# Two expert stages as streams of blocks over both token halves, and the last expert stage, feed-forward stage and attention opening in one stream

## The chip, the cores and the metric

The kernel runs on the 8 NeuronCores of one Trainium2 chip, each core on four of the 32 sequences (4 x 256 tokens of 128 features). On a core five engines run beside each other, each with its own queue of instructions, and wait for each other by semaphores: TensorE (PE: matrix products; its weight loads are shown as PEld), VectorE (DVE), ScalarE (ACT), GpSimd (POOL) and SyncE (SP, which issues DMAs). The metric is the device time in microseconds of the slowest core.

## The reference, cut to what matters

Twelve layers follow each other on x; the last six count here.

```python
    x = x + 0.5 * _L2_ffn_ref(_layernorm(x, axis=-1), L2_ffn_Wr, L2_ffn_Wg, L2_ffn_Wu, L2_ffn_Wd, L2_ffn_Sg, L2_ffn_Su, L2_ffn_Sd)
    x = x + _L2_attn_ref(_layernorm(x, axis=-1), L2_attn_W_qkv)
    x = x + 0.5 * _L2_ffn_ref(_layernorm(x, axis=-1), L2_ffn_Wr, L2_ffn_Wg, L2_ffn_Wu, L2_ffn_Wd, L2_ffn_Sg, L2_ffn_Su, L2_ffn_Sd)
    x = x + 0.5 * _L3_ffn_ref(_layernorm(x, axis=-1), L3_ffn_w_gate, L3_ffn_w_up, L3_ffn_w_down)
    x = x + _L3_attn_ref(_layernorm(x, axis=-1), L3_attn_w_qkv, L3_attn_b_qkv, L3_attn_w_out, L3_attn_b_out)
    x = x + 0.5 * _L3_ffn_ref(_layernorm(x, axis=-1), L3_ffn_w_gate, L3_ffn_w_up, L3_ffn_w_down)
```

The expert layer (`_L2_ffn_ref`) has 16 routed experts of hidden size 64, two of them chosen per token, and one shared expert of size 128:

```python
        shared = jax.nn.silu(xf @ Sg) * (xf @ Su) @ Sd
        probs = jax.nn.softmax(xf @ Wr, axis=-1)
        topk_p, topk_i = jax.lax.top_k(probs, K)
        ...
            y = jax.nn.silu(xf @ wg) * (xf @ wu) @ wd
            return (acc + y * c[:, None], None)
```

The plain layer (`_L3_ffn_ref`) is a gated product of hidden size 384. The last attention divides two score matrices, `attn_num / attn_denom`, of rotated and unrotated features (elu + 1) of 16 heads.

## The kernel before, in words

The layers are stages, written one after the other; the order on each engine is the order of the code. A stage is one block of instruction streams, and at its end all engines meet in a barrier (the rows at L186). x (8 tiles of 128 tokens) stays in SBUF. Feed-forward stages take the tokens in two halves of 4 tiles (`turn(t, nxt)`, t = 0, 1). Stages 6 and 8 are `ffn2`, 7 is `att2`, 9 and 11 are `ffn3`, 10 is `att3`.

**An expert stage** (`ffn2`) treats the 16 routed experts in eight pairs, j = 0 to 7, and the shared expert as ninth pair, j = 8. For a pair TensorE makes in `pair(t, j)` three products of 512 columns: the pick (L1101: each token's weight for the two experts, spread over their 2 x 64 hidden rows), gate (L1104) and up (L1105). ScalarE makes the tanh (L1055) and copies the pick (L1060); VectorE makes gate (L999) and up (L1001), GpSimd multiplies by the pick (L1041). The down product, `down(t, j)` (L1086), adds into one bank over all nine pairs, two pairs later. The shared pair has no pick and needs no GpSimd. At the end of a half VectorE adds the bank to x (L1022).

Beside half 0 runs the routing of half 1: norm statistics (`norm_stats`, L337 to L347) after gate 0, GpSimd's power (L374), normalising (`norm_apply`, L359) after gate 1, transposes on TensorE and a copy into `ffn_xT`, logits (L549); then on VectorE, in class `Route2`, the steps `shift`, `first`, `second`, `split` (the weights as three bf16 parts, L589 to L599); the transposes of these weights on TensorE (`turn_weights`, L604), and their cast into wT (`weights_in`, L609). The same for half 0 runs at the end of the stage ahead: `opens` names the class whose steps 0 to 7 (`tensor`, `scalar`, `vector`) that stage runs in its last turn as `side`.

```python
                    for j in range(NP):
                        pair(t, j)
                        if j >= 2:
                            down(t, j - 2)
    ...
                    down(t, NP - 2)
                    down(t, NP - 1)
```

**The last attention** (`att3`) takes one sequence (2 tiles) per turn and works in eight pairs of heads. Its opening: transposes and projection (L2219), ScalarE's relu and exponential (L2142 to L2148), features on VectorE (L1938), the swap product (L2224) and rotation, then each of the two feature kinds cut into three bf16 parts (`round_first`, `cut_rest`, `round_second`, `cut_last`). SyncE writes the parts to DRAM (`write`, L2100) and reads them back as rows of q and k (`read`, six DMAs for one kind and half of the heads, L2114 and L2116). With the rows TensorE makes denominators and numerators (L2236); ScalarE inverts a denominator by logarithm and exponential (L2175, L2179), VectorE makes the miss (L2003, L2000) and the first weight (L2014, L2011). A table load (L2200) stands at the head of ScalarE's queue in this stage.

Of the kernel before, what the change touches and what calls it, by code (L numbers as in the profile page):

```python
# [28 lines left out]
STAGES = [1] + list(range(3, 12))  # L29
# [90 lines left out]
def network(nc, ins, out):  # L120
# [4 lines left out]
    with ctx:  # L125
# [50 lines left out]
        opens = {1: Plain, 2: None, 4: Route1, 5: Route2, 7: Route2, 8: Plain, 10: Plain}  # L176
        for n in STAGES:
            g["hands_on"] = n != STAGES[-1]
            if n == 3:
                spread = ctx.enter_context(ExitStack())  # L180
                g["q_spread"] = spread.enter_context(nc.sbuf_tensor("q_spread", [P, HEADS // 2 * S * 4], F32))
                g["prob_spread"] = spread.enter_context(nc.sbuf_tensor("prob_spread", [P, 4 * 13 * WIN], F32))
# [225 lines left out]
def turn_next(pe, g, ln, ps, signal):  # L408
# [4 lines left out]
    last.then_inc(signal.sem, 1)  # L413
# [116 lines left out]
class Route2(Plain):  # L530


    def __init__(self, nc, g, sb, pre):
        super().__init__(nc, g, sb, pre)
        N, E = 4, 16
        self.prob, self.rest, self.key, self.one1, self.one2, self.weight, self.left = (
            sb(pre + n, [P, N, E]) for n in ("prob", "rest", "key", "one1", "one2", "weight", "left"))
# [47 lines left out]
    def split(self, dve, k):  # L585
        parts, rounded, left = self.g["parts"], self.rounded, self.left
        ch = Chain(dve, self.splitting, k)
        dve.wait_ge(self.weight_ready.sem, self.weight_ready.at(k, 1))
# [12 lines left out]
    def turn_weights(self, pe, k):  # L601
        pe.wait_ge(self.was_split.sem, self.was_split.at(k, 1))
# [7 lines left out]

    def tensor(self, pe, ln, step):
# [4 lines left out]
        if step == 7:  # L616
            self.turn_weights(pe, 0)
# [7 lines left out]
    def vector(self, dve, step):  # L625
        if step == 3:
            self.shift(dve, 0)
        if step == 4:
            self.first(dve, 0)
        if step == 5:  # L630
            self.second(dve, 0)
        if step == 6:
            self.split(dve, 0)
        if step == 7:
            self.weights_in(dve, 0, 0)
# [324 lines left out]

def ffn2(nc, g, NB, pre, handed):

    N, E = 4, 16
    NP = E // 2 + 1
    HID = 3
    with ExitStack() as ctx:
        sb = lambda name, shape, dt=F32: ctx.enter_context(nc.sbuf_tensor(name, shape, dt))
        ln = norm_parts(nc, g, sb, pre, N, handed)
        xT, wT, pick = g["ffn_xT"], g["wT"], g["pick"]
# [3 lines left out]
        way, opened, side = Route2(nc, g, sb, pre), g["opened"], opening(nc, g, sb, pre)  # L973
        pair_ps, tanhed, gated, hid_used = (Signal(nc, pre + n, NP) for n in ("pair_ps", "tanhed", "gated", "hid_used"))
        share_ready, hid_ready = Signal(nc, pre + "share_ready", NP - 1), Signal(nc, pre + "hid_ready", NP - 1)
        chain = Signal(nc, pre + "chain", NP)
        added = Signal(nc, pre + "added")
        misc, acc = g["bank"][0], g["bank"][1]
        gb, ub, cb = g["bank"][2:4], g["bank"][4:6], g["bank"][6:8]
        turns = NB * 2 // N  # L980
        if ln["next"] is not None:
            ln["next"]["x_done"] = (added.sem, added.at(turns - 1, 1))

        def use(t):

            return t - 1 if opened else t

        with nc.Block() as block:
            @block.vector
            def _(dve):  # L990
                def turn(t, nxt):
                    ch = Chain(dve, chain, t)
                    for j in range(NP):
                        dve.wait_ge(tanhed.sem, tanhed.at(t, j + 1))

                        if j >= HID:
                            dve.wait_ge(hid_used.sem, hid_used.at(t, j - HID + 1))
                        h = hid[:, j % HID, :]
                        ch.did(dve.scalar_tensor_tensor(out=h, in0=th[:, j % 2, :], scalar=1.0, in1=gb[j % 2][:, :], op0=ALU.add, op1=ALU.mult))  # L999
                        ch.settle()  # L1000
                        dve.tensor_tensor(h, h, ub[j % 2][:, :], ALU.mult).then_inc(gated.sem, 1)  # L1001
                        if j == 0:
                            norm_stats(dve, g, ln, nxt)
                        if j == 1:
                            norm_apply(dve, g, ln, nxt)
                        if nxt is not None:
# [1715 lines left out]
```

## Time and profile before

| | us |
|---|---|
| median of 3 runs | 812.77 |
| lowest, highest | 800.31, 820.49 |
| profiled execution | 798.42 |
| its span (slowest core, 3) | 796.4 |
| spans of the 8 cores | 784.0 to 796.4 |
| mean granted TensorE clock of the cores | 0.903 to 0.917 |

The rows below are of that core and execution. Times count from the start of the span. A clock of 1.0 is 2.4 GHz, 0.5 is 1.2 GHz; a mean in between is a stretch with both.

### The profile page before, as it was taken

The page shows a single profiled execution, that of the slowest core. Times are in us where ns is not written, and L with a number is a line of the kernel's source. Part 1 is how long each engine was busy: PE and PEld are TensorE (multiplying, and loading weights), DVE is VectorE, ACT ScalarE, POOL GpSimd, SP SyncE. Part 2 cuts the span into 40 slices and gives each one's busy share as a digit, 9 for nine tenths or more (in the row PEclk, how much of TensorE's full clock was granted, in tenths as well). Part 3 has the DMA queues.
Part 4 walks back from the last instruction along what each step waited for, and adds up shares of the span by engine and source line. Part 5 has one row for each costly group of instructions (what it writes and reads, how often), then busy time and mean ns, then how long its engine had stood idle before and what let it go on. Part 6 is the DMA issues. An engine that isn't in the chain of part 4 may idle for free. (4 is left out here: it accounts for less than half of the span.)

```text
span 796.4 us, 16618 instructions; the slowest of 8 cores (784.0 to 796.4 us)
## 1 busy us (share of the span) xinstructions
PE 670.7 (84%) x6792; PEld 454.5 (57%) x6792; DVE 466.1 (59%) x1097; ACT 303.5 (38%) x645; POOL 224.8 (28%) x195
## 2 busy tenths in 40 slices
PE   3899999787789898988988898759898459898887
PEld 2676777475477676776764555635465225454444
DVE  6776677545152535353365763446757358987965
ACT  1475666210335353523001322313232348576541
POOL 2313251016110202020001332003241157887550
PEclk9899999968799999998677999869999659899999
DMA  7700000000000000000000000000000143333100
GB/s 181 229 2 2 2 2 3 20 20 1 0 4 2 4 2 3 2 2 2 1 0 1 0 1 0 1 0 1 0 2 1 31 140 93 97 103 114 60 1 27
DMA packets 16235, 23.08 MB, mean 29 GB/s; under 512 B 1776, under 2 KB 12400, under 8 KB 16032
## 3 DMA queue, kind: packets, MB, share of 16 engines
q1 hardware_dynamic: 15104, 21.50, 9.3%
q8 instruction: 54, 0.88, 0.5%
q10 hardware_dynamic: 1056, 0.52, 0.2%
q14 instruction: 21, 0.17, 0.1%
HBM read 18.35 MB, written 3.67 MB: 28 GB/s over the span
## 5 line engine op out<-in xcount | busy, mean ns | idle before, releaser
L2065 POOL TENSOR_TENSOR att_w_fix<-att_miss,att_w 128x512 f32<-128x512 f32 x48 | 65.7, 1382 | 32.0 <-DVE att_w L2011 32.0
L1041 POOL TENSOR_TENSOR ffn_hid<-ffn_hid,ffn_share 128x512 f32<-128x512 f32 x32 | 40.7, 1271 | 113.6 <-DVE ffn_hid L1001 109.3
L1055 ACT ACTIVATE ffn_th<-bank 128x512 f32<-128x512 f32 x36 | 21.6, 599 | 103.7 <-PE bank L1105 103.7
L911 PE MATMUL bank<-wt,ffn_own 128*128 128x128 f32 x256 | 49.8, 362 | 8.1 <-DVE ffn_own L811 8.1
L2236 PE MATMUL bank<-att_q_rows,att_k_rows 72*128 72x256 bf16 x256 | 41.1, 296 | 17.5 <-DVE att_miss L2000 9.0
L1663 ACT ACTIVATE att_prob<-bank,att_low 128x256 f32<-128x256 f32 x128 | 50.2, 476 | 13.9 <-DVE att_low L1512 11.1
L2455 POOL TENSOR_TENSOR att_moved<-att_masked,att_low 128x408 f32<-128x408 f32 x16 | 13.9, 868 | 141.3 <-DVE att_low L2406 141.3
L911 PEld LDWEIGHTS bank<-wt,ffn_own 128*128 128x128 f32 x256 | 44.7, 265 | 15.0 <-DVE ffn_own L811 12.5
L1512 DVE TENSOR_REDUCE att_low<-bank 128x4 f32<-128x1024 f32 x32 | 39.1, 1223 | 23.9 <-PE bank L1754 23.9
L999 DVE SCALAR_TENSOR_TENSOR ffn_hid<-ffn_th,bank 128x512 f32<-128x512 f32 x36 | 24.6, 684 | 44.4 <-ACT ffn_th L1055 44.3
L2272 PE MATMUL bank<-att_w,att_v 128*32 128x256 f32 x256 | 47.4, 409 | 2.1 <-POOL att_w_fix L2065 1.3
L1086 PEld LDWEIGHTS bank<-wd,ffn_hid 128*128 128x128 f32 x288 | 37.2, 192 | 15.9 <-issue 13.4
L2236 PEld LDWEIGHTS bank<-att_q_rows,att_k_rows 72*128 72x128 bf16 x256 | 23.0, 103 | 39.9 <-DVE att_miss L2000 12.4
L2175 ACT ACTIVATE att_inv<-bank 128x512 f32<-128x512 f32 x64 | 34.8, 598 | 18.5 <-PE bank L2236 18.5
L1748 PE MATMUL bank<-att_k,att_q_heads 64*64 64x256 f32 x512 | 40.2, 389 | 1.4 <-DVE att_q_steps L1470 0.8
L2275 PE MATMUL bank<-att_w_fix,att_v 128*32 128x256 f32 x192 | 40.4, 390 | 0.0
L1086 PE MATMUL bank<-wd,ffn_hid 128*128 128x128 f32 x288 | 38.3, 277 | 0.9 <-DVE ffn_hid L1001 0.7
L2589 PE MATMUL bank<-mix,prob_spread 128*102 128x128 f32 x256 | 31.9, 279 | 8.4 <-DVE prob_spread L2426 7.7
L1104 PE MATMUL bank<-ffn_xT,wg 128*128 128x512 f32 x64 | 38.0, 678 | 0.0
L2398 DVE COPY att_v<-bank 102x512 f32<-102x512 f32 x16 | 11.1, 692 | 44.3 <-PE bank L2566 44.3
L2179 ACT ACTIVATE att_inv<-att_inv 128x512 f32<-128x512 f32 x64 | 37.0, 636 | 0.0
L1768 PE MATMUL bank<-const,att_prob 128*128 128x128 f32 x256 | 35.1, 279 | 1.0 <-DVE att_probT L1506 1.0
(362 smaller groups left out, 1467.4 us busy)
## 6 DMA issues: line engine op xcount, KB each, us to landing
att_q_rows<-parts_dram SPq DMA_DIRECT2D x48, 96.0 KB
att_k_rows<-parts_dram SPq DMA_DIRECT2D x48, 96.0 KB
parts_dram<-att_parts SPq DMA_DIRECT2D x8, 384.0 KB, 3.1
wqkv<-in_L_attn_w_qkv_dram SPq DMA_DIRECT2D x1, 1536.0 KB, 11.2
const<-in_const_dram SPq DMA_DIRECT2D x1, 588.0 KB, 4.7
wd<-in_L_ffn_Wd_dram SPq DMA_DIRECT2D x1, 576.0 KB, 7.7
ffn_raw_int<-in_ffn_w_dram SPq DMA_DIRECT2D x1, 576.0 KB, 4.4
x_all<-in_L_attn_x_dram ACTq DMA_DIRECT2D x2, 256.0 KB, 4.5
```

Source lines behind the costliest of these rows:

```text
L911: last = pe.matmul(acc[:, k * P:(k + 1) * P], own[:, e % OWN, k * P:(k + 1) * P], g["wt"][:, WE1 + e, :], start=(e == 0 and k == 0), stop= ...
L1041: pool.tensor_tensor(h, h, share[:, j % 2, :], ALU.mult).then_inc(hid_ready.sem, 1)
L1086: last = pe.matmul(acc[:, k * P:(k + 1) * P], hid[:, j % HID, k * P:(k + 1) * P], g["wd2"][:, j, :], start=(j == 0 and k == 0), stop=(j == ...
L1104: pe.matmul(gb[j % 2][:, :], wg, xT[:, t, :], start=True, stop=True)
L1512: dve.tensor_reduce(low[:, u % 2, :], unit_b[u % 2].rearrange("p half two c -> p (half two) c"), AX.X, ALU.max, negate=True).then_inc(low_ ...
L1663: last = act.activation(prob[:, u % 2, two, half, :], unit_b[u % 2][:, half, two, :], ACT.Exp, bias=low[:, u % 2, 2 * half + two:2 * half ...
L1748: pe.matmul(unit_b[u % 2][cols, half, two, :], q_heads[rows, t % 2, 4 * u + 2 * two + m, :, :].rearrange("p h i -> p (h i)"), k[rows, t % ...
L2065: pool.tensor_tensor(flat(w_fix[:, place % 4]), miss[:, n % 4, :], flat(w[:, n % 6]), ALU.mult).then_inc(w_pool.sem, 1)
L2179: act.activation(inv[:, n % 4, :], inv[:, n % 4, :], ACT.Exp, scale=-1.0).then_inc(inverted.sem, 1)
L2236: last = pe.matmul(banks[e][:, j * S:(j + 1) * S], k_rows[:, kind, 2 * p + e, j * P:(j + 1) * P], q_rows[:, kind, 2 * p + e, :], start=Tru ...
L2272: last = pe.matmul(o_b[32 * grp:32 * grp + 32, 0:S], v[:, t % 2, j, at:at + 32], w[:, (2 * n + e) % 6, j, :], start=(m == 0 and j == 0), s ...
L2275: last = pe.matmul(o_b[32 * grp:32 * grp + 32, 0:S], v[:, t % 2, j, at:at + 32], w_fix[:, by_pool(2 * n + e) % 4, j, :], start=False, stop ...
```

## The change

1. `ffn2` (now stage 6 alone) has no turns: one list of 18 blocks, `expert_blocks()`, in which the shared pair comes first for half 0 and last for half 1. Half 0 is added to x while half 1's blocks run. `hid` gets a fourth buffer.
2. `Route2` no longer transposes and casts half 0's weights in the stage ahead: `turn_weights` and `weights_in` stand in the expert stage itself, ahead of its first block on TensorE, and ahead of gate 1 on VectorE. Its steps on VectorE move back by one, `split` follows `second` at once; `att2` runs the steps at other places of its last two turns.
3. Stages 8 and 9 are gone from the list of stages. `att3` has a first block of streams with 24 blocks, `last_items()`: 13 expert blocks, the three plain pairs of half 0, the other five expert blocks, the three plain pairs of half 1; in between four norms (`norms`) and the opening of attention block 0. The attention's turns are a second block, behind a block end, with the table load at its head.

The diff, cut to its core:

```diff
-STAGES = [1] + list(range(3, 12))
+STAGES = [1, 3, 4, 5, 6, 7, 10, 11]
...
     def turn_weights(self, pe, k):
-        pe.wait_ge(self.was_split.sem, self.was_split.at(k, 1))
+        if k >= 1:
+            pe.wait_ge(self.was_split.sem, self.was_split.at(k - 1, 1))
...
     def vector(self, dve, step):
-        if step == 3:
+        if step == 4:
             self.shift(dve, 0)
-        if step == 4:
+        if step == 5:
             self.first(dve, 0)
-        if step == 5:
+        if step == 6:
             self.second(dve, 0)
-        if step == 6:
-            self.split(dve, 0)
-        if step == 7:
-            self.weights_in(dve, 0, 0)
+            self.split(dve, 0, 1)
...
+def expert_blocks():
...
+    return [(0, j) for j in range(9)] + [(1, j) for j in range(1, 9)] + [(1, 0)]
...
+def last_items():
...
+    blocks = [("experts", half, j) for half, j in expert_blocks()]
+    plain = lambda half: [("plain", half, j) for j in range(3)]
+    return blocks[0:13] + plain(0) + blocks[13:18] + plain(1)
...
+        LAST_R0, LAST_Q0, LAST_R1, LAST_Q1 = 8, 15, 20, 23
...
+                for n in range(len(items)):
+                    if n == 1:
+                        way.weights_in(dve, 0, 0)
+                    gate(n)
+                    if n == 0:
+                        norm_stats(dve, g, norms[0], None, 1)
+                    if n == 1:
+                        norm_apply(dve, g, norms[0], None, 1)
...
+                    if n == LAST_R0 + 1:
+                        add_half(0, LAST_R0, o_b)
+                        norm_stats(dve, g, norms[1], None, 0)
+                    if n == LAST_R0 + 2:
+                        norm_apply(dve, g, norms[1], None, 0)
+                    if n == LAST_Q0 + 1:
+                        add_half(0, LAST_Q0, turned)
+                        norm_stats(dve, g, norms[2], None, 0)
+                    if n == LAST_Q0 + 2:
+                        norm_apply(dve, g, norms[2], None, 0)
+                    if n == LAST_R1:
+                        features(dve, 0)
+                        turn_swapped(dve, 0)
+                        add_half(1, LAST_R1, o_b)
+                        norm_stats(dve, g, norms[3], None, 1)
+                        norm_apply(dve, g, norms[3], None, 1)
+                        cut_rest(dve, 0, 0)
+                        cut_last(dve, 0, 0)
...
+            @block.sync
+            def _(sp):
+                write(sp, 0, 0)
+                read(sp, 0, 0, 0)
+                write(sp, 0, 1)
+                read(sp, 0, 1, 0)
...
+                    if n == LAST_R1:
+                        round_first(act, 0, 0)
+                        linear(act, 1)
+                        exponentials(act, 1)
+                        round_second(act, 0, 0)
+                        plain_in(act, 1)
+                        round_first(act, 0, 1)
+                        round_second(act, 0, 1)
...
+                way.turn_weights(pe, 0)
+                for n in range(len(items)):
+                    if n == LAST_R0 + 4:
+                        turn_next(pe, g, norms[1], turned, plain_ps)
+                    if n == LAST_Q0 + 4:
+                        turn_next(pe, g, norms[2], turned, s["xT_ps"], 2)
+                    if n == LAST_R1 + 1:
+                        down(n - 2)
+                        swap(pe, 0)
+                        down(n - 1)
+                        pe.wait_ge(s["swapped"].sem, 1)
+                        project(pe, 1)
+                        pe.wait_ge(share_ready.sem, shares[-1])
+                        turn_next(pe, g, norms[3], share_b[1], plain_ps)
+                    pair(n)
...
+                denominators(pe, 0, 0)
+                denominators(pe, 0, 1)
+                pe.wait_ge(s["v_ready"].sem, 1)
+                swap(pe, 1)
```

How the instructions stand on the engines. First TensorE at the border from stage 7 to the expert stage behind it, before: the weights' transposes (`parts`) stand ahead of the border (the branches), expert pair 0 behind it.

```order
L604 MATMUL bank<-const,parts 128x128 x4
L1247 UNCONDITIONAL_BRANCH
L1074 UNCONDITIONAL_BRANCH
L1101 MATMUL bank<-wT,pick 128x512
L1104 MATMUL bank<-ffn_xT,wg 128x512
L1105 MATMUL bank<-ffn_xT,wu 128x512
```

And now, TensorE at the same place:

```order
L2215 UNCONDITIONAL_BRANCH
L609 MATMUL bank<-const,parts 128x128 x4
L2253 MATMUL bank<-ffn_xT,sgu 128x512
L2254 MATMUL bank<-ffn_xT,sgu 128x512
L2248 MATMUL bank<-wT,pick 128x512
L2253 MATMUL bank<-ffn_xT,wg 128x512
L2254 MATMUL bank<-ffn_xT,wu 128x512
```

The transposes moved behind the border, and the shared pair (`sgu`) stands between them and the first pick, which needs wT. VectorE at the start of the same stage now (`att_10_hid` is gate and up of a block, `norm` the norm of half 1, L614 the cast into wT):

```order
L2094 SCALAR_TENSOR_TENSOR att_10_hid<-att_10_th,bank 128x512
L2096 TENSOR_TENSOR att_10_hid<-att_10_hid,bank 128x512
L338 BN_STATS att_10_norm_stats<-x_all 128x6 x4
L340 TENSOR_TENSOR att_10_norm_apart<-att_10_norm_stats 128x4
L341 TENSOR_TENSOR att_10_norm_mv<-att_10_norm_stats 128x4
L343 TENSOR_TENSOR att_10_norm_mv<-att_10_norm_apart 128x4
L344 SCALAR_TENSOR_TENSOR att_10_norm_mv<-att_10_norm_mv,eps 128x4
L345 SCALAR_TENSOR_TENSOR att_10_norm_mean<-att_10_norm_apart,att_10_norm_stats 128x4
L348 SCALAR_TENSOR_TENSOR att_10_norm_var<-att_10_norm_mv 128x4
L614 CAST wT<-bank 48x512
L2094 SCALAR_TENSOR_TENSOR att_10_hid<-att_10_th,bank 128x512
```

Before, the cast stood in the stage ahead, and gate 1 came right behind the statistics. Last, TensorE from block 20, the last shared pair, on (`feat` is the swap product, `wqkv` the projection, `wt` with `ffn_xT` the plain pairs of half 1):

```order
L2253 MATMUL bank<-ffn_xT,sgu 128x512
L2254 MATMUL bank<-ffn_xT,sgu 128x512
L2229 MATMUL bank<-wd,att_10_hid 128x128 x8
L2034 MATMUL bank<-att_10_feat,const 128x512
L2229 MATMUL bank<-wd,att_10_hid 128x128 x4
L2029 MATMUL bank<-att_10_xT,wqkv 128x256 x2
L413 MATMUL bank<-const,xn 128x128 x4
L2253 MATMUL bank<-ffn_xT,wt 128x512
L2254 MATMUL bank<-ffn_xT,wt 128x512
```

Before, the swap and the projection stood behind the last down products of stage 9 and a border; now they stand ahead of the plain pairs of half 1.

## Rows read from the trace of the kernel before

**Rows 1.** Windows: stretch, us; busy us per engine (instructions); PEclk, DMA share, GB/s.

```profile
534.40:601.30 66.90, 61.52 (x252) 34.96 (x252) 41.38 (x91) 19.61 (x37) 22.35 (x18) 0.96 0.00 1
620.50:648.20 27.70, 11.96 (x28) 5.97 (x28) 7.68 (x13) 14.55 (x28) 7.12 (x5) 0.52 0.24 75
```

**Rows 2.** Timeline, steady expert blocks in stage 6: start us, busy us, engine, instruction.

```profile
481.66 0.39 PE L1101 MATMUL bank<-wT,pick 48*128 48x512 bf16 x1
...
483.80 1.05 PE L1086 MATMUL bank<-wd,ffn_hid 128*128 128x128 f32 x8
...
484.78 0.39 PE L1101 MATMUL bank<-wT,pick 48*128 48x512 bf16 x1
```

**Rows 3.** Timeline, border from stage 7 to stage 8 and its first blocks.

```profile
531.61 1.11 PE L604 MATMUL bank<-const,parts 128*128 128x128 f32 x4 [6.35 <-DVE parts L599]
532.76 0.68 DVE L609 CAST wT<-bank 48x512 bf16<-48x512 f32 x1 [1.21 <-PE bank L604]
...
534.39 0.58 PE L1101 MATMUL bank<-wT,pick 48*128 48x512 bf16 x1 [1.67 <-PEq L186]
...
538.62 0.60 PE L1101 MATMUL bank<-wT,pick 48*128 48x512 bf16 x1
...
540.07 0.69 DVE L1001 TENSOR_TENSOR ffn_hid<-ffn_hid,bank 128x512 f32<-128x512 f32 x1
...
546.43 0.39 PE L1101 MATMUL bank<-wT,pick 48*128 48x512 bf16 x1
```

**Rows 4.** Timeline and window, half boundary in stage 6.

```profile
457.52 1.84 PE L1104 MATMUL bank<-ffn_xT,sgu 128*128 128x512 f32 x2
...
464.29 0.39 PE L1101 MATMUL bank<-wT,pick 48*128 48x512 bf16 x1
457.50:461.50 4.00, 4.00 (x12) 1.92 (x11) 1.35 (x3) 0.39 (x1) 1.26 (x1) 0.57 0.00 0
```

**Rows 5.** Timeline, half boundary in stage 8.

```profile
565.22 0.66 PE L604 MATMUL bank<-const,parts 128*128 128x128 f32 x4 [2.31 <-DVE parts L599]
...
565.72 1.02 PE L1104 MATMUL bank<-ffn_xT,sgu 128*128 128x512 f32 x2
...
570.82 0.39 PE L1101 MATMUL bank<-wT,pick 48*128 48x512 bf16 x1
```

**Rows 6.** Timeline, addition to x and norm in stage 9.

```profile
610.32 0.69 DVE L1173 TENSOR_TENSOR x_all<-bank,x_all 128x512 f32<-128x512 f32 x1 [1.25 <-PE bank L1216]
...
611.04 0.87 DVE L337 BATCH_NORM_STATS2 ffn_next_stats<-x_all 128x6 f32<-128x128 f32 x4
...
612.81 1.01 POOL L374 TENSOR_TENSOR ffn_next_rstd<-ffn_next_var,power 128x4 f32<-128x4 f32 x1 [8.60 <-DVE ffn_next_var L347]
...
613.99 1.13 DVE L359 SCALAR_TENSOR_TENSOR xn<-x_all,ffn_next_mean,ffn_next_rstd 128x128 f32<-128x128 f32 x4
```

**Rows 7.** Timeline, normalising in stage 8 beside GpSimd's products.

```profile
578.43 2.14 DVE L359 SCALAR_TENSOR_TENSOR xn<-x_all,ffn_next_mean,ffn_next_rstd 128x128 f32<-128x128 f32 x4
```

**Rows 8.** Timeline, first and fourth pick of stage 6.

```profile
426.50 0.37 PE L1101 MATMUL bank<-wT,pick 48*128 48x512 bf16 x1 [2.24 <-PEq L186]
...
438.24 0.39 PE L1101 MATMUL bank<-wT,pick 48*128 48x512 bf16 x1
```

**Rows 9.** Timeline, opening of the last attention.

```profile
620.49 1.28 ACT L2200 ACT_TABLE_LOAD   x1 [4.42 <-PEq L186]
...
630.76 0.40 SPq L2100 DMA_DIRECT2D parts_dram<-att_parts  x1
...
642.39 1.09 ACT L2175 ACTIVATE att_inv<-bank 128x512 f32<-128x512 f32 x2 [2.37 <-PE bank L2236]
...
644.57 0.68 DVE L2003 TENSOR_TENSOR att_miss<-bank,att_inv 128x512 f32<-128x512 f32 x1
...
648.23 1.89 PE L2236 MATMUL bank<-att_q_rows,att_k_rows 72*128 72x256 bf16 x8 [4.18 <-DMA att_k_rows<-parts_dram]
...
649.30 0.69 DVE L2014 TENSOR_TENSOR att_w<-bank,att_inv 128x512 f32<-128x512 f32 x1 [3.46 <-PE bank L2236]
```

More of the change, by code:

```diff
@@ L972, in ffn2 @@
         hid = sb(pre + "hid", [P, HID, N * P])
[L973 to L977, printed above, removed]
+        way, side = Route2(nc, g, sb, pre), opening(nc, g, sb, pre)
+        items = expert_blocks()
+        has_share = [j >= 1 for half, j in items]
+        shares = [sum(has_share[:n]) for n in range(len(items) + 1)]
+        LAST0, LAST1 = 8, 17
+        pair_ps, tanhed, gated, hid_used, share_ready, hid_ready, added = (
+            Signal(nc, pre + n) for n in ("pair_ps", "tanhed", "gated", "hid_used", "share_ready", "hid_ready", "added"))
+        gating = Signal(nc, pre + "gating", len(items))
         misc, acc = g["bank"][0], g["bank"][1]
         gb, ub, cb = g["bank"][2:4], g["bank"][4:6], g["bank"][6:8]
[L980 to L986, printed above, removed]
+        ln["next"]["x_done"] = (added.sem, 1)
         with nc.Block() as block:
@@ L1024, in _, with gate @@
-                dve.nop().then_inc(added.sem, 1)
-                if not opened:
-                    way.shift(dve, 0)
-                    way.first(dve, 0)
-                    way.second(dve, 0)
-                    way.split(dve, 0)
-                    way.weights_in(dve, 0, 0)
-                each_turn(dve, turns, turn)
+                def gate(n):
+                    dve.wait_ge(tanhed.sem, n + 1)
+                    if n >= HID:
+                        dve.wait_ge(hid_used.sem, n - HID + 1)
+                    h = hid[:, n % HID, :]
+                    ch.did(dve.scalar_tensor_tensor(out=h, in0=th[:, n % 2, :], scalar=1.0, in1=gb[n % 2][:, :], op0=ALU.add, op1=ALU.mult))
+                    ch.settle()
+                    dve.tensor_tensor(h, h, ub[n % 2][:, :], ALU.mult).then_inc(gated.sem, 1)
@@ L1133, in ffn3 @@
+                down(LAST1 - 1)
+                down(LAST1)
 def ffn3(nc, g, NB, pre, handed):
@@ L1383, in turn @@
                         project(t + 2)
-                    if nxt is None and side is not None:
-                        for step in range(3):
-                            side.tensor(pe, ln, step)
                     pe.wait_ge(s["v_ready"].sem, s["v_ready"].at(t, 1))
@@ L1982, in add_out, with _ @@
+        with nc.Block() as block:
+            @block.vector
+            def _(dve):
                 def add_out(t):
```

640 lines of the change are left out of this document (375 added, 265 removed).

## The prediction, made before the changed kernel ran

> **What bounds the kernel now.** I read the stages first (busy time by stretch), then the order of work inside the ones that the change touches, then the chain from the last feed-forward stage to the first weights of the last attention. In the second expert stage TensorE is busy 61.5 of 66.9 us at a mean granted clock of 0.96 [rows 1]. In steady state an expert block is TensorE's alone: the pick of a block starts 3.12 us after that of the block before, of which pick, gate and up take 2.14 and the down product of two blocks earlier 0.98 [rows 2]. So inside the streams there is nothing to win but TensorE's idle time. There is much of it in the opening of the last attention: 12.0 of 27.7 us busy, clock 0.52 [rows 1], because one chain runs there: project, features, split, write to DRAM, read back as rows; the first numerators start at 648.23, the first weight at 649.30 [rows 9].
>
> I count from the profiled run: span 796.4, time 798.42 us. It lies near the lowest run shown (800.31) and 14.35 under their median (812.77).
>
> **Where the half boundary goes.** The change's first aim, no drain between halves, is worth little. In stage 8 the shared block's pair starts at 565.72 and the next half's first pick at 570.82, 5.10 us later [rows 5]. The work in between is a pair without pick (2.14 - 0.32 = 1.8) and three down products (2.9), 4.7 in all: 0.4 us is idle. The stream moves two of those down products behind the next half's first picks, and removes the 0.4. It gives that back: the half is added to x after block 9's gate, with the norm's statistics behind it on VectorE (add 0.72, statistics to GpSimd's start 1.77 [rows 6]), so block 10's gate is late and TensorE waits about 1.3 us at block 12. The stage of before has the like after its first gate. I count 0 for it, with 1 either way. The fourth buffer of `hid` buys nothing (in rows 2 TensorE waits for no buffer), and the zeroing of v on GpSimd, now at the stream's start, lies where GpSimd has no work. What stays as it was: the split of the routing weights still stands behind gate 6, and the weights' transposes wait for it 2.3 us [rows 5].
>
> **The start of each stream.** Here the order costs. Before, the routing weights were transposed and cast at the end of the stage ahead, 1.11 and 0.68 [rows 3], and expert pair 0 ran at once. Now the stage opens with the transposes (1.11), then the shared pair; pair 1 needs the cast, and VectorE has the cast behind gate 0 and the norm statistics of half 1. From the stage's first instruction, with the low clock that the first pair has now (534.39 to 538.62, 4.23 with a pick of 0.58 [rows 3]):
> transposes 1.1, shared pair 3.65; then TensorE is idle until gate 0 is done (540.07 + 0.69 - 538.62 = 2.14 [rows 3]), the statistics (1.77 [rows 6]) and the cast (0.68): 4.7 with the signal. Pair 1, at the low clock again after that idle, 4.23; pair 2 follows. Pair 3 stands behind half 1's transposes, which wait for tanh and gate 1 (2.14) and the normalised tokens (2.14 while GpSimd multiplies [rows 7]; 1.13 alone [rows 6]) and 0.3: 4.6 after pair 1's end. Sum: 18.3 us to the fourth block. Before it was 12.04 in stage 8 [rows 3] and 11.74 in stage 6 [rows 8]. If the clock stays up during pair 1, 2.1 less.
>
> The stages start earlier, though. Stage 8: the split ended when the transposes began, 531.6, and a stage border takes 532.76 + 0.68 to 534.39 = 0.95, so the stream starts at 532.55 instead of 534.39: -1.84. In stage 7 the logits now stand ahead of the last attention's transposes and the end of routing behind its last addition to x; no row shows that order, so I put one TensorE group of that place, 1.1, either way. Stage 6: at least the cast (0.68) goes, at most cast and transposes (1.8); the last products before them are not moved, so I take 0.9.
> Stage 6: 18.3 - 11.74 - 0.9 = **+5.7**. Stage 8: 18.3 - 12.04 - 1.84 = **+4.4**.
>
> **From block 8 to the first weight of the attention.** Blocks 3 to 8 keep their order. Before, 565.72 to 649.30, 83.6 us. After, from block 8's pick:
> block 9 at 3.1. From there to the down product of block 20 (call its end T): eight blocks with a pick, 25.0; three plain ones of 2.8, 8.4; the last shared pair 1.8, three down products 2.9, projection and swap of attention block 0 some 0.9 each: 6.5. Two stalls: turn_next ahead of blocks 12 and 19 waits for the chain from a half's last down product: signal 0.2, add 0.72, statistics 1.77, a gate 1.42 in front of the normalising, that itself 2.14, transposes 0.3: 6.6 us, of which TensorE fills 3.1; 3.5 lost each (0.5 of it the transposes). And 1.5 (0 to 3) before the swap, which waits for features behind gate 20. Together 48.4.
> From T to the first weight: add 0.9, statistics 1.8, GpSimd's power 1.1, normalising 1.2, then on VectorE and ScalarE rest, second rounding and last part, 2.0: the write to DRAM is issued at T + 7.0. From that write to the numerators it was 648.23 - 630.76 = 17.5 us, to the first weight 18.5 [rows 9]: two writes, twelve reads, all in turn on SyncE's queue. That gives T + 25.5 by the rows of q and k. But the stage is now cut by a block end, which SyncE reaches after its last read, about T + 22; border 0.95; then ScalarE loads its table (1.28), logarithm and exponential of the first pair (642.39 to 644.57: 2.2) and two misses: T + 27.3 [rows 9]. So this table load, hidden before, now counts. The last three plain blocks and the second projection lie beside the DMA chain and are free; if they run at the low clock they end with it, +1.5. The reads of the second heads' rows move behind the border too; they land about T + 34 and are asked for 10 us after the first weight: free.
> 3.1 + 48.4 + 27.3 = 78.8: **-4.8**.
>
> **The clock.** In stage 6 the same shared pair took 1.84 for its first product against 1.02 in stage 8, the clock of those 4 us was 0.57, and the boundary took 6.77 us instead of 5.10 [rows 4, 5]; both followed the same idle of 2.3 us. So an idle of that length drops the rate to 1.2 GHz sometimes, at 1.7 us each. The stream has two stalls of 3; I count one fall, **+1.7** (0 to 3.4).
> The Trainium skill (page "TensorE: Matmul & The Clock Gate", section "Part 1: The HAM clock gate") says that the half rate is the default and that recent activity alone lifts it. By that rule both stalls drop the clock and the forecast is 1.7 later. Rows 4 agree with it, rows 5 do not.
>
> **Sum:** 5.7 + 4.4 - 4.8 + 1.7 + 0 = **+7.0 us**, 805.4 for a run like the profiled one, 0.9% and within what a measurement of this kernel tells from no change (2%). The level of such runs lies between the profiled one and the median shown; from their middle, 805.6, I give **812.6**.
>
> **Rivals.**
> A. The stream pays for itself: pair 1 at the full clock in both streams (-4.2), no fall at the stalls (-1.7), stage 7's order to the good (-1.1), stage 6 a further 0.9 earlier: 7.0 - 7.9 = -0.9, 804.7. For it: TensorE kept its clock through the 2.3 us of rows 5. Against it: 4.7 us is twice that. Chance 0.20.
> B. The other side, slower by over 2%: TensorE's clock falls in every gap of the streams, four of them beyond what I count (stall at 12 or 19, the split's wait in both stages, the gap before the last plain blocks), and each costs a whole block at half rate, 4.2 + 2.0 against 3.1, so 3.1, and the two halves of stage 6 another such: 7.0 + 5 x 3.1 = +22, 828. It decides from an idle of about 2.3 us on, if that drops the clock always. For it rows 4, against it rows 5 and the 0.96 of rows 1. Chance 0.15.
> C. The change is no stream at the end: if VectorE's chain at block 20 takes longer than I sum, everything behind T moves with it; each us is a us; at 3 us more, 815.6. That lies in the forecast's spread.
> D. Faster by over 2%: the order would have to hide the casts at both starts and the block end; VectorE's order speaks against it. 0.08, for what I do not see.
>
> **How the numbers follow.** Forecast (0 to +14) 0.57, A 0.20, B 0.15, D 0.08. B gives the chance of slower, 0.15, D that of faster, 0.08, the rest 0.77. The range: low end is A's with its bounds on the profiled run's level (798.4 - 1), high end B's; 797 to 827 leaves out D and the tail of B.
>
> **What would show it.** In the profile after: the second pick of either stream some 9.4 us after the stage's first product, released by the cast; a gap on TensorE of 3 us ahead of the transposes at blocks 12 and 19; the table load at the second block's start with the first weight 4 to 5 us behind the border; the write to DRAM about 7 us after block 20's down product. I would be wrong if the second pick comes straight behind the shared pair, if blocks run longer than 3.12, or if rows arrive long after the border.

## The result and the profile after

| series | changed kernel, median us | before, median us | ratio, 95% interval |
|---|---|---|---|
| first (4 runs each) | 825.32 | 806.54 | 1.0158 [1.0080, 1.0237] |
| e1_after_again (10 and 25 runs) | 803.03 | 798.59 | 1.0078 [1.0049, 1.0107] |
| e12_after_third (10 and 13 runs) | 804.15 | 798.96 | 1.0078 [1.0040, 1.0116] |

The change makes the kernel a little slower. The first series said +1.6%; two later ones, with more runs, both say +0.8%, which is 6.2 us. Two executions of the first series (837 and 872 us) had several cores at a much lower clock and count in its median, not in its ratio. The three medians lie in the range of the prediction (797 to 827).

The first series is not explained by the order of work alone. Its profile (813.29 us, span 811.5) lists the cores so:

```profile
core 3: 789.0 us, clock 0.924
...
core 6: 811.5 us, clock 0.882
```

The stretch that differs is the last attention's loop, whose code the change leaves alone. The windows of 80 us in that loop, core 3 and then core 6 (stretch; busy us of PE, PEld, DVE, ACT, POOL; PEclk; DMA share; GB/s):

```profile
650.00:730.00 80.00, 73.03 (x496) 38.67 (x496) 70.06 (x117) 54.57 (x109) 65.63 (x53) 0.93 0.34 104
```
```profile
655.00:735.00 80.00, 75.30 (x445) 38.60 (x446) 64.87 (x109) 49.75 (x99) 61.77 (x49) 0.77 0.33 97
```

TensorE is busy longer and gets less done (445 against 496 matrix products): a lower granted clock, on cores 0, 1, 6 and 7, for which the loop takes 133 to 135 us where it takes 123 on the others. The 0.77 is no mean of 1.0 and 0.5 alone: the windows 670 to 680 and 710 to 720 of core 6, with TensorE busy throughout, both show 0.81, neither 1.0 nor 0.5. Of the cores that count in the ratios, 6 of 24 in the first series had a mean clock under 0.895, and none of 144 in the two later ones. So I read the change itself from the series of e12.

**Where the time went.** From the traces, medians of the eight cores in us. The first mark is the logits of the opening ahead of stage 6; "9th block" is the first product of the ninth block of the half (shared before, block 8 after). In a stream the shared pair, which has no pick, is the first block; "second pick" and "fourth pick", here and in the prediction, are those of the second and fourth block:

```
stretch                              before  after(e1) after(e12)  forecast of the difference
logits -> 4th pick of stage 6          25.4    29.9      29.9        +5.7
-> 9th block                           19.3    19.4      19.4         0
-> first product of stage 7            38.0    36.7      36.7         0 (1 either way)
-> 4th pick of the last expert stage   51.0    53.8      54.4        +4.4
-> 9th block                           19.3    19.4      19.4         0
-> first weight of the attention       83.9    83.3      84.2        -4.8 and +1.7
-> first product of the last stage    123.7   123.1     123.1         0
-> end                                 17.4    17.4      17.4         0
whole                                 378.0   382.8     384.9        +7.0
```

The rows of after are of e12_after_third, core 5, its slowest. Timeline, start of the last stream, answering to [rows 3]:

```profile
538.06 1.09 PE L609 MATMUL bank<-const,parts 128*128 128x128 f32 x4 [4.89 <-PEq L187]
538.94 1.91 PE L2253 MATMUL bank<-ffn_xT,sgu 128*128 128x512 f32 x2
540.65 1.29 PE L2254 MATMUL bank<-ffn_xT,sgu 128*128 128x512 f32 x2
543.32 0.69 DVE L2096 TENSOR_TENSOR att_hid<-att_hid,bank 128x512 f32<-128x512 f32 x1
...
545.53 0.68 DVE L614 CAST wT<-bank 48x512 bf16<-48x512 f32 x1
546.26 0.61 PE L2248 MATMUL bank<-wT,pick 48*128 48x512 bf16 x1 [4.33 <-DVE wT L614]
550.51 0.60 PE L2248 MATMUL bank<-wT,pick 48*128 48x512 bf16 x1
...
552.57 2.15 DVE L360 SCALAR_TENSOR_TENSOR xn<-x_all,att_norm_mean,att_norm_rstd 128x128 f32<-128x128 f32 x4
...
555.03 0.39 PE L2248 MATMUL bank<-wT,pick 48*128 48x512 bf16 x1
```

The second pick comes 8.2 us after the stage's first product, released by the cast behind gate 0; both picks after the 4.33 us of idle take 0.6 us, as at 1.2 GHz in [rows 3], where one at 2.4 GHz takes 0.39. The fourth pick is at +17.0, where [rows 3] has 12.04. Next, blocks 7 to 13 (the transposes of the weights, block 8's and block 9's pick, the token transposes ahead of block 12, block 12's pick, the first plain pair), answering to [rows 5, 7]:

```profile
573.82 0.66 PE L609 MATMUL bank<-const,parts 128*128 128x128 f32 x4 [2.30 <-DVE parts L603]
574.41 0.39 PE L2248 MATMUL bank<-wT,pick 48*128 48x512 bf16 x1
579.21 0.39 PE L2248 MATMUL bank<-wT,pick 48*128 48x512 bf16 x1
...
585.46 0.39 PE L2248 MATMUL bank<-wT,pick 48*128 48x512 bf16 x1
589.62 0.33 PE L413 MATMUL bank<-const,xn 128*128 128x128 f32 x1 [0.97 <-DVE xn L360]
590.89 0.85 PE L413 MATMUL bank<-const,xn 128*128 128x128 f32 x3 [0.94 <-DVE xn L360]
591.68 0.39 PE L2248 MATMUL bank<-wT,pick 48*128 48x512 bf16 x1
...
596.39 1.02 PE L2253 MATMUL bank<-ffn_xT,wt 128*128 128x512 f32 x2
```

After each wait the block is longer than the 3.12 us of [rows 2], which the prediction named as a sign of being wrong: 4.80 from block 8 to 9, and from block 12 to the plain pair 4.71. Block 11 to 12 takes 6.22, 3.1 of it the stall. Last, block 19's pick, the shared pair, the last down product of block 20, the write to DRAM, the table load, the first numerators, the first weight; this answers to [rows 9]:

```profile
617.00 0.60 PE L2248 MATMUL bank<-wT,pick 48*128 48x512 bf16 x1
...
623.82 1.02 PE L2253 MATMUL bank<-ffn_xT,sgu 128*128 128x512 f32 x2
...
629.79 1.05 PE L2229 MATMUL bank<-wd,att_hid 128*128 128x128 f32 x8
...
638.56 0.40 SPq L2066 DMA_DIRECT2D parts_dram<-att_parts  x1
...
654.60 1.28 ACT L2442 ACT_TABLE_LOAD   x1 [6.63 <-PEq L2085]
...
656.31 1.04 PE L2049 MATMUL bank<-att_q_rows,att_k_rows 72*128 72x256 bf16 x4 [4.47 <-DMA att_k_rows<-parts_dram]
...
658.73 0.68 DVE L2326 TENSOR_TENSOR att_w<-bank,att_inv 128x512 f32<-128x512 f32 x1
```

Block 19 takes 6.82 us to the shared pair. With T = 629.79 + 1.05 = 630.84, the write goes out at T + 7.7 and the first weight starts at T + 27.9. The windows of the stream's first 67 us and of the opening, answering to [rows 1]:

```profile
538.00:605.00 67.00, 58.34 (x214) 32.62 (x215) 37.47 (x87) 16.60 (x31) 19.50 (x15) 0.87 0.00 1
630.80:658.70 27.90, 16.25 (x63) 9.11 (x62) 12.79 (x29) 10.83 (x20) 9.49 (x8) 0.79 0.27 82
```

The clock of the expert blocks is 0.87 where it was 0.96, and 3 us more of the stretch are idle.

### The profile page after: what moved, and what is told of

The parts are those of the page before. It is cut to its first block and busy times, and to the rows that moved or that the text cites. A ratio compares the mean times of both kernels' runs of the same rounds, so it can differ in the third digit from the quotient of the medians.

```text
span 811.5 us, 16598 instructions; the slowest of 8 cores (789.0 to 811.5 us)
## 1 busy us (share of the span) xinstructions
PE 686.8 (85%) x6792; PEld 455.7 (56%) x6792; DVE 464.5 (57%) x1093; ACT 303.2 (37%) x644; POOL 229.9 (28%) x199
## 5 line engine op out<-in xcount | busy, mean ns | idle before, releaser
L1649 ACT ACTIVATE att_prob<-bank,att_low 128x256 f32<-128x256 f32 x128 | 50.2, 476 | 13.6 <-DVE att_low L1498 10.8
L2469 PE MATMUL bank<-att_w,att_v 128*32 128x256 f32 x256 | 53.8, 461 | 0.5 <-POOL att_w_fix L2366 0.5
L912 PE MATMUL bank<-wt,ffn_own 128*128 128x128 f32 x256 | 43.4, 328 | 11.4 <-DVE ffn_own L812 11.3
L912 PEld LDWEIGHTS bank<-wt,ffn_own 128*128 128x128 f32 x256 | 38.6, 234 | 17.4 <-DVE ffn_own L812 16.1
L2472 PE MATMUL bank<-att_w_fix,att_v 128*32 128x256 f32 x192 | 47.2, 457 | 0.0
L2094 DVE SCALAR_TENSOR_TENSOR att_hid<-att_th,bank 128x512 f32<-128x512 f32 x24 | 16.4, 685 | 42.0 <-ACT att_th L2187 41.9
L2187 ACT ACTIVATE att_th<-bank 128x512 f32<-128x512 f32 x24 | 14.3, 597 | 67.8 <-PE bank L2254 67.8
L2777 PEld LDWEIGHTS bank<-mix,prob_spread 128*102 128x102 f32 x256 | 29.7, 172 | 10.4 <-DVE prob_spread L2614 8.7
L2156 POOL TENSOR_TENSOR att_hid<-att_hid,att_share 128x512 f32<-128x512 f32 x16 | 20.4, 1273 | 49.4 <-DVE att_hid L2096 49.4
L2312 DVE SCALAR_TENSOR_TENSOR att_miss<-bank,att_inv 128x512 f32<-128x512 f32 x48 | 31.4, 681 | 4.4 <-ACT att_inv L2421 4.4
L2697 ACT COPY att_mixed<-bank 102x512 f32<-102x512 f32 x32 | 18.8, 586 | 40.4 <-PE bank L2777 36.8
```

What stands on the lines that cost most here:

```text
L912: last = pe.matmul(acc[:, k * P:(k + 1) * P], own[:, e % OWN, k * P:(k + 1) * P], g["wt"][:, WE1 + e, :], start=(e == 0 and k == 0), stop= ...
L1649: last = act.activation(prob[:, u % 2, two, half, :], unit_b[u % 2][:, half, two, :], ACT.Exp, bias=low[:, u % 2, 2 * half + two:2 * half ...
L2469: last = pe.matmul(o_b[32 * grp:32 * grp + 32, 0:S], v[:, t % 2, j, at:at + 32], w[:, (2 * n + e) % 6, j, :], start=(m == 0 and j == 0), s ...
L2472: last = pe.matmul(o_b[32 * grp:32 * grp + 32, 0:S], v[:, t % 2, j, at:at + 32], w_fix[:, by_pool(2 * n + e) % 4, j, :], start=False, stop ...
L2777: last = pe.matmul(mix_b[half][0:BK, (u % 4) * P:(u % 4 + 1) * P], prob[:, u * BK:(u + 1) * BK], g["mix"][:, :, :].rearrange("p g i -> p ( ...
```

## The experiments

| run | ratio to before, 95% interval | whole stretch of the table above, median us |
|---|---|---|
| e2_stage6_only | 1.0032 [1.0000, 1.0064] | 382.4 |
| e3_last_only | 1.0003 [0.9968, 1.0037] | 380.4 |
| e9_cast_first | 0.9921 [0.9877, 0.9966] | 371.3 |
| e4_open_first | 0.9893 [0.9825, 0.9961] | 369.7 |
| e5_fill | 0.9819 [0.9772, 0.9867] | 364.3 |
| e6_table_early | 0.9889 [0.9841, 0.9937] | 369.4 |
| e7_route_early, e11_route_again | 0.9742 [0.9700, 0.9784], 0.9773 [0.9717, 0.9829] | 357.6, 357.9 |
| e8_all_three | 0.9741 [0.9684, 0.9797] | 357.3 |
| e10_before_early | 0.9919 [0.9874, 0.9963] | 369.5 |

**The changed kernel again, twice** (no edit).

> The changed kernel again. Theory O (order): the loss lies in the order of work at the start of the two streams and around the last one, about 6 us on a core whose clock is as before, and the rest of the 12.6 us between the two is the slowest core's lower granted clock, which comes and goes on other cores from run to run. Then the time is 1.008 to 1.02 of before, the cores whose clock is low in the last attention's loop (0.76 to 0.81 on cores 0, 1, 6 and 7 in the first profile) are others this time, and where the clock there is above 0.9 the stretch from the first weight to the last stage takes 122 to 125 us, as before. Theory C (clock): the change itself lowers the clock in that loop. Then at least four cores show 0.76 to 0.81 and 133 to 135 us there again, and no run gets under 1.012.

> The changed kernel a third time, to settle which of the two ratios so far (1.0158 at first, 1.0078 in e1_after_again) is its own. Theory O: 1.005 to 1.010, the median over all cores and runs 5 to 7 us over that of before, and at most one core in ten below a mean clock of 0.895. Theory C: 1.012 or more, with a quarter of the cores below 0.895, as in the first three runs.

1.0078 both times. In both profiles the loop takes 122.4 to 123.2 us on every core. Over all cores of the runs compared the median span is 795.6 and 796.9 us, against 790.2 and 789.4 of before in the same series: +5.4 and +7.5. Theory C falls. The profile of e2 below says the same: its last expert stage and last attention are those of before, and yet cores 6 and 7 show 0.81 for most of the loop (670 to 680 and 710 to 720, for instance) and take 129.0 and 132.7 us for it. What lowers the clock on such cores stays open.

**The two parts alone.** The kernel before, with some stages taken from the changed kernel (N marks them); first e2, then e3, which leaves out stages 8 and 9 since att3N does their work:

```diff
-        stages = [ffn0, att0, ffn0, ffn1, att1, ffn1, ffn2, att2, ffn2, ffn3, att3, ffn3]
+        stages = [ffn0, att0, ffn0, ffn1, att1, ffn1, ffn2N, att2, ffn2, ffn3, att3, ffn3]
+        stages = [ffn0, att0, ffn0, ffn1, att1, ffn1, ffn2, att2N, ffn2, ffn3, att3N, ffn3]
```

> Only the second expert stage as a stream; everything from the last expert stage on as in the kernel before. Theory O: the stage keeps what it lost in the first profile, 69.0 to 72.8 us from its first product to the next stage's (and 3.0 of that given back by its earlier start), so 0 to +4 us, 1.000 to 1.005 of before. The first wait is the second pick's, 9 us after the stage's first product. Theory C: this part has no share in the clock of the last loop, 1.000 to 1.005 as well; so it only says how much is left for the other part.

> Only the stream of 24 blocks from the last experts into the last attention (with the attention stage ahead of it that opens it); the second expert stage as in the kernel before. Theory O: +2 to +5 us on a core at the clock of before (start of the stream +5.7, border -2 to -4, block 8 to the first weight 0 to -4), 1.003 to 1.012 of before by the slowest core, and low clock in the last loop on some cores only as often as in before. Theory C: nearly all of the loss, 1.011 to 1.02, and 0.76 to 0.81 in the last loop on four cores or more.

The ratio of e3 lies under what was expected, but the ratio goes by the slowest core. By the median over all cores of the runs compared, e2 is +3.8 us and e3 +3.3 (794.0 and 793.5 against 790.2). In the profiles the whole stretch is +4.4 and +2.4. The two add up to about the whole.

**The opening of the streams.** VectorE's order at the start of either stream. e4_open_first makes the whole edit, e9_cast_first only the first of it (n == 0 for n == 1):

```diff
                 for n in range(len(items)):
-                    if n == 1:
+                    if n == 0:
                         way.weights_in(dve, 0, 0)
+                        norm_stats(dve, g, ln, 1)
+                        norm_apply(dve, g, ln, 1)
                     gate(n)
-                    if n == 0:
-                        norm_stats(dve, g, ln, 1)
-                    if n == 1:
-                        norm_apply(dve, g, ln, 1)
```

> The changed kernel, but VectorE casts the routing weights, takes the other half's norm statistics and normalises it ahead of the first gate of each stream, when it has nothing else to do, not behind gate 0 and gate 1. Theory O: the second pick then follows the shared pair at once, 4.8 instead of 8.8 us after the first product, the fourth block 11.5 to 12.6 instead of 17.6; 5 to 6 us less in each stream, 10 to 12 in all, so 0.997 to 1.005 of before. A rival, that these waits are not what sets the end (the clock falls at the start anyway, or the half boundary waits instead): 4 us or less of the 12 come, 1.008 to 1.015. Theory C: the starts are won, the loop stays slow on four cores, 1.003 to 1.01.

> The changed kernel with only the cast of the routing weights moved ahead of the first gate of each stream; the norm statistics stay behind gate 0 and the normalising behind gate 1. It splits what the early opening (e4_open_first) won. Theory O, by the prediction's own sum: the second pick comes 4.8 us after the stage's first product in place of 8.8, but the fourth block still waits for the other half's tokens (gate 1, then 2.14 us, then the transposes), so of the 7 us that the early opening won per stream 3 to 4 come here, and the fourth block stands at 13.5 to 14.5: 0.998 to 1.002 of before. Rival: the fourth block is set by the cast alone, and all 6 to 7 come: 0.989 to 0.992. Or by the tokens alone: nothing comes, 1.006 to 1.009.

More came than expected: with all three steps ahead the change turns from +0.8% to -1.1%, and the cast alone brings most of it. That is nearest to e9's first rival, by which the cast alone sets the fourth block. Timeline of e9_cast_first, core 0, same place as above:

```profile
520.93 1.08 PE L609 MATMUL bank<-const,parts 128*128 128x128 f32 x4 [4.89 <-PEq L187]
...
525.36 0.60 PE L2248 MATMUL bank<-wT,pick 48*128 48x512 bf16 x1
525.89 1.21 PE L2253 MATMUL bank<-ffn_xT,wg 128*128 128x512 f32 x2
...
527.90 0.39 PE L2248 MATMUL bank<-wT,pick 48*128 48x512 bf16 x1
...
532.02 0.85 PE L413 MATMUL bank<-const,xn 128*128 128x128 f32 x3 [0.82 <-DVE xn L360]
...
532.80 0.39 PE L2248 MATMUL bank<-wT,pick 48*128 48x512 bf16 x1
```

The second pick is at +4.4 with no wait, and its block takes 2.54 us to the next pick, not 4.25 as after the wait above. The fourth pick is at +11.9; the tokens make it wait 0.82 us. The first theory for e9 had priced the wait and not the clock behind it.

**What a wait costs.** e5 is e4 with two products of no use (`fill`) ahead of the tokens of block 12, and the same at block 19 and ahead of `turn_weights` in block 7 of both streams:

```diff
                     if n == LAST_R0 + 4:
+                        fill(pe, g, turned, 2)
                         turn_next(pe, g, norms[1], turned, plain_ps)
```

> The kernel with the early opening (e4_open_first), and where TensorE would wait for VectorE inside the streams it runs two products of no use (128x512, 1.02 us each) into a bank that is written anew right behind them: ahead of the weights' transposes in block 7 of both streams, and ahead of the token transposes at blocks 12 and 19. The output is not touched. Theory G: it is the wait that lowers TensorE's clock and so costs twice, the wait and then the next pair at 1.2 GHz: block 8 to block 9 goes from 4.8 to 3.1 us, block 12 to the next pair from 4.8 to 3.1, block 19 to the shared pair from 6.7 to 3.9, some 6 us in the last stream, 0 to 1.7 in the first; 0.980 to 0.985 of before. Rival: the pairs behind the waits are slow for another reason (their data, the turn of the clock at that time of the program): nothing is won, 0.988 to 0.992.

Timeline of e5, core 0: the transposes of the weights with what is left of their wait, block 8's and block 9's pick; then block 11's pick, the fill, the token transposes, block 12's pick, the first plain pair; then block 19's pick and the shared pair:

```profile
552.98 0.66 PE L614 MATMUL bank<-const,parts 128*128 128x128 f32 x4 [0.58 <-DVE parts L608]
553.56 0.39 PE L2251 MATMUL bank<-wT,pick 48*128 48x512 bf16 x1
...
556.69 0.39 PE L2251 MATMUL bank<-wT,pick 48*128 48x512 bf16 x1
...
562.93 0.39 PE L2251 MATMUL bank<-wT,pick 48*128 48x512 bf16 x1
...
565.96 1.88 PE L419 MATMUL bank<-ffn_xT,const 128*128 128x512 f32 x4
567.68 0.27 PE L413 MATMUL bank<-const,xn 128*128 128x128 f32 x1
568.37 0.85 PE L413 MATMUL bank<-const,xn 128*128 128x128 f32 x3 [0.41 <-DVE xn L360]
569.15 0.39 PE L2251 MATMUL bank<-wT,pick 48*128 48x512 bf16 x1
...
572.18 1.02 PE L2256 MATMUL bank<-ffn_xT,wt 128*128 128x512 f32 x2
...
592.64 0.39 PE L2251 MATMUL bank<-wT,pick 48*128 48x512 bf16 x1
...
596.53 1.02 PE L2256 MATMUL bank<-ffn_xT,sgu 128*128 128x512 f32 x2
```

The transposes come no earlier (block 11 to 12 still takes 6.22), but block 12 takes 3.03 instead of 4.71. On all eight cores block 8 takes 3.1, block 12 3.0 and block 19 3.9, and the way from the ninth block to the first weight goes from 82.6 to 77.8 us (84.2 in the changed kernel). Theory G holds.

**The routing one block earlier.** In e7 (on top of e4) the second half's steps move up, while `turn_weights` stays in block 7:

```diff
-                    if n == 3:
+                    if n == 2:
                         way.shift(dve, 0)
-                    if n == 4:
+                    if n == 3:
                         way.first(dve, 0)
...
-                    if n == 2:
+                    if n == 1:
                         turn_next(pe, g, norms[0], turned, way.xT_ps)
-                    if n == 3:
+                    if n == 2:
                         way.logits(pe, 0, 1)
```

> The kernel with the early opening (e4_open_first), and the routing of the second half one block earlier in both streams: token transposes in block 1, logits in 2, and on VectorE shift, first, second and split behind gates 2 to 5; the weights' transposes stay in block 7. Theory: they find the split weights ready, so the wait of some 2 us in block 7 goes, and the clock does not fall behind it (block 8 to 9 in 3.1 us, not 4.8): 2 to 3.7 us less in each stream, 4 to 7 in all, 0.980 to 0.985 of before. Rival: VectorE, which then has more behind its early gates, becomes the one that is waited for in blocks 3 to 6, and what is won in block 7 is lost there: 0.988 to 0.993.

> The kernel of e7_route_early once more, beside the one above and the runs of the kernel before on this chip: 0.970 to 0.979 of before.

Nearly twice what was expected (whole stretch 12 us less than in e4): fourth pick to ninth block 16.2 instead of 19.4 in both streams, and from there to the first weight 77.8 and 79.0 instead of 82.6. Timeline of e7, core 1, the stall at block 12 that the edit does not touch:

```profile
558.46 0.39 PE L2244 MATMUL bank<-wT,pick 48*128 48x512 bf16 x1
562.62 0.33 PE L413 MATMUL bank<-const,xn 128*128 128x128 f32 x1 [0.97 <-DVE xn L360]
563.89 0.85 PE L413 MATMUL bank<-const,xn 128*128 128x128 f32 x3 [0.94 <-DVE xn L360]
564.68 0.39 PE L2244 MATMUL bank<-wT,pick 48*128 48x512 bf16 x1
567.71 1.02 PE L2249 MATMUL bank<-ffn_xT,wt 128*128 128x512 f32 x2
```

The same stall, 6.22 us from pick to pick, and yet block 12 runs at full speed (3.03). Of the 16 cores of e7 and e11 block 12 was slow on 6, of the 8 of e4 on all. That the missing wait in block 7 does this is argued, not shown: the edit also shifts the later blocks in time. Five of the 6 slow cores are all those whose second pick came 4.43 us behind the stage's first product; on the other 11 it came after 3.75 to 4.23.

**The table load** goes from the head of the last block to the end of the block ahead, behind the last tanh (on top of e4).

```diff
+                act.add_instruction(mybir.InstLoadActFuncSet(name=nc.get_next_instruction_name(), act_func_set_id=6))
                 round_first(act, 1, 0)
...
-                act.add_instruction(mybir.InstLoadActFuncSet(name=nc.get_next_instruction_name(), act_func_set_id=6))
                 each_turn(act, NB, turn)
```

> The kernel with the early opening (e4_open_first), and ScalarE loads its table for the last attention at the end of the block ahead, behind its last tanh, not at the head of the next. Theory: the load (1.28 us, at the block's border) stands in the chain to the first weight: 1.2 us less from block 8 to the first weight, 0.987 to 0.989 of before. Rival: the rows of the numerators end last (they land as the load ends), so the load is hidden and nothing changes; 0.989. The difference is read from the traces, since the timing alone may not tell it.

First numerators and first weight, e4_open_first core 2, then e6_table_early core 4:

```profile
631.94 1.03 PE L2047 MATMUL bank<-att_q_rows,att_k_rows 72*128 72x256 bf16 x4 [4.99 <-DMA att_k_rows<-parts_dram]
634.33 0.68 DVE L2322 TENSOR_TENSOR att_w<-bank,att_inv 128x512 f32<-128x512 f32 x1
```
```profile
632.88 0.71 PE L2047 MATMUL bank<-att_q_rows,att_k_rows 72*128 72x256 bf16 x4 [4.58 <-DMA att_k_rows<-parts_dram]
633.88 0.68 DVE L2323 TENSOR_TENSOR att_w<-bank,att_inv 128x512 f32<-128x512 f32 x1
```

The first weight follows 1.0 instead of 2.4 us behind the numerators, and counted from block 20's last down product it comes at +26.2 to 26.9 instead of +27.5 to 28.0, about the 1.2 us expected. It does not reach the end. From the ninth block to the first weight the median is 82.9 against 82.6 us, with block 19 slow on 7 of 8 cores instead of 4. And the last stage takes 18.8 us on all cores instead of 17.4, because its first products run at the low clock (1.91 and 1.76 us for two); without this edit 3 cores of e9 show the same 18.8. Why they do is open, so the worth of this edit is too.

**All together, and the order of before mended too.** e8 adds e6's and e7's edits and the fill at blocks 12 and 19 to e4. e10 gives the kernel before e4's and e7's edits in its two expert stages.

> The early opening, the routing one block earlier, the early table load, and the products of no use at blocks 12 and 19 together. If each part is worth what the theories say, 10 to 13 us less than with the early opening alone, 0.973 to 0.977 of before. If the waits for VectorE in the streams only move, 0.98 or more.

> The kernel before the change with the same mending of VectorE's order in its two expert stages: statistics and normalising of the second half ahead of the first gate, and the routing one block earlier. It asks what the streams themselves are worth once both orders have their early opening. Theory: the wait of 2 us for the weights' transposes goes in both stages, the fall of the clock behind it with it (1.7 in the second expert stage), and 1 to 2 us at the start of each: 6 to 9 us, 0.988 to 0.993 of before; against 0.974 of the changed kernel with the same mending, so that the streams are worth some 10 us. Rival: the streams are worth nothing and the gain is VectorE's order alone: 0.972 to 0.978.

e8 is as expected and no better than e7. e10 against e11, on one chip: 0.9919 and 0.9773; medians over the cores 783.3 and 772.4 us. So the streams themselves are worth some 11 us as soon as both kernels have VectorE's order mended (6 to 7 of it from the ninth block to the first weight, 85.0 us in e10 against 77.8 and 79.0), and the version to keep is e7: 2.3 to 2.6% under the kernel before, 3% under the changed one.

## Why the prediction was right and wrong

The sum, +7.0 us (0.9%), stands against +6.2 by the two larger series and +12.6 by the first; "no change within 2%" holds in the larger ones and is left open by the first, whose 5.6 us beyond the sum go with a low clock in a loop that no step of mine concerned. But the agreement is luck in part: the sum came out by errors that cancel, too little for the clock against too much for the starts and the half boundary.

- **The step that failed is the clock: "I count one fall, +1.7."** In the last stream there are three on most cores: at block 8 (4.80 for 3.12), block 12 (4.71 for 3.03) and block 19 (6.82 for 3.9), together 6.3 us, 4.6 more than counted. In the three profiles of the changed kernel block 8 is slow on 16 of 24 cores, block 12 on all, block 19 on 20. The sum gave the wait ahead of block 8 no fall, as core 3 of before had kept its clock there [rows 5]. e5 shows that the waits do it, by keeping TensorE busy in them. Rival B had the mechanism, with a price per fall (3.1) that was too high for two of the three; its 828 is also what the range's high end should have been, not 827.
- **From block 8 to the first weight, -4.8**, was near without the clock: 78.8 us by my sum, 77.8 in e5. With the falls it is 84.2 in e12, so +0.3 in place of -4.8 + 1.7. Its parts: stall at block 12 3.1 (3.5 forecast), the write at T + 7.7 (7.0), first weight at T + 27.9 (27.3), the table load 4.1 us ahead of the first weight (4 to 5).
- **The start of each stream** was priced too high: +4.5 and +2.8 to 3.4 instead of +5.7 and +4.4. The order was as forecast, in the last stream with the second pick 8.2 (9.4) and the fourth 17.0 us (18.3) behind the first product, where the shared pair's second product ran mostly at the full clock, 1.29 us; in stage 6, where on the same core it took 1.91, they are at 8.8 and 17.7. The removal of this wait alone, in e9, wins 11.5 to 13.6 us of the whole stretch (371.3 against 382.8 and 384.9), so it is worth more than the whole loss.
- **The half boundary, 0**: 38.0 to 36.7. This is the clock again: before, 36.3 to 36.5 us on three cores and 38.0 on the five where the clock fell, after, 36.7 on most and 38.4 on the others. On cores of like clock the difference is +0.4.
- **Rival A** (pair 1 at the full clock by itself) did not happen in the changed kernel; e9 shows that one moved line nearly brings it (2.2 to 2.5 us for that pair in place of 4.25). **D**, faster by over 2%, needed both e4 and e7.

On the rule from the Trainium skill (page "TensorE: Matmul & The Clock Gate", section "Part 1: The HAM clock gate"): by it both stalls of the last stream should drop the clock, and in the changed kernel the one at block 12 did on all 24 cores and the one at block 19 on 20, so there it was the better guide than [rows 5]. In e7 and e11 the stall at block 12 is as long and the clock stays on 10 of 16 cores. No rule follows from these counts: a stall that follows another is forgiven too, as that at block 19 is on 4 of 8 cores of e4, each with a slow block 12 before it.

## What to carry to other kernels

A wait on the engine that sets the time is paid twice when the clock falls behind it: price it as the idle time plus the next block at the low rate (1.7 to 2.9 us here), and as an upper bound do so for every wait, not for one. When blocks are joined into a stream, look at the first two blocks and ask which engine is idle there: VectorE had all its time at the start and yet the cast that TensorE waited for stood behind a gate that had to wait itself. And mend the old order in the same way before judging the new: the stream lost 6 us as it was made and wins 11 when both are mended.

## What the runs showed of the hardware that was not expected

- The same wait of 2.3 us ahead of block 8 lowered the clock or did not, and which it did went with something some 35 us earlier. In the three profiles of the changed kernel, both streams, block 8 was slow (4.8 us) in all 20 cases where the second pick came 8.1 to 8.4 us behind the stage's first product, since the clock had risen early in the shared pair's second product, and took 3.12 in all 28 where it came after 8.6 to 8.8. So the length of a wait does not decide by itself.
- With block 7's wait gone, the unchanged stall at block 12 slowed 6 of 16 cores, with it 8 of 8; the shift in time may have done this.
- Products of no use in a wait shortened the stretch from the ninth block to the first weight by 4.8 us (82.6 to 77.8), though no result came earlier in the wait itself.
- In one profile four of eight cores, two of each die, ran 80 us of the loop at a mean clock of 0.77 to 0.78, with TensorE busy 94 to 95% of the time and 0.81 in windows where it never paused; the same kernel showed 122.4 to 123.2 us for that loop on all cores in two later profiles.
